# A graph network on one core: sixteen places instead of eight for the attention layers' gathered rows, and the first layer's result kept in DRAM for the residual mix

## The chip, the cores and the metric

The kernel runs on one core of one Trainium2 chip. The core has a matrix engine (TensorE, PE in the profile, with its weight loads as PEld), a vector engine (VectorE, DVE), an activation engine (ScalarE, ACT), a general engine that here writes the descriptors of indirect DMAs (GpSimd, POOL) and a queue engine that issues plain DMAs (SyncE, SP). The metric is the device time of one execution in microseconds (us). Before the change it is 12249.88 us, the median of 3 runs (12240.82 to 12254.65).

## The reference

Four graph blocks work on 3125 nodes of 128 features and 100,000 edges; each adds its result to `x`. The change touches only the last of them, five attention layers. `src` and `dst` there hold the 100,000 edges and one loop edge for each node:

```
def _gat_layer(x, src, dst, ea, W, We, a_src, a_dst, a_edge, b, n):
    h = x @ W
    e = ea @ We
    s = (h @ a_src)[src] + (h @ a_dst)[dst] + e @ a_edge
    s = leaky_relu(s, 0.2)
    smax = segment_max(s, dst, num_segments=n)
    ex = exp(s - smax[dst])
    denom = segment_sum(ex, dst, num_segments=n)
    alpha = ex / denom[dst]
    out = segment_sum(h[src] * alpha[:, None], dst, num_segments=n)
    return out + b

x0 = _gat_layer(x, ..., layer 0)
h = x0
for i in range(3):
    c = _gat_layer(h, ..., layer i + 1)
    beta = log(0.2 / (i + 1) + 1.0)
    h = 0.8 * c + 0.2 * x0
    h = (1.0 - beta) * h + beta * (h @ mid_ws[i])
    h = leaky_relu(h, 0.01)
return _gat_layer(h, ..., layer 4)
```

`x0`, the result of layer 0, comes back in layers 1 to 3. That is the residual mix.

## The kernel before, in words

The nodes stand in 25 blocks of 128 rows (`NB`), so a full set of node rows is a tile of 128 partitions by 3200 floats, 1600 KB. There are five such tiles, `X`, `H`, `AGG`, `TA` and `TB`, and a still larger one, `REC`. Before the attention layers the kernel has sorted all edges by destination into tiles of 128 edges, so that all edges of one tile end in one block of nodes. There are 832 tiles (`NT_D`), handled in groups of eight (`GT`): 104 groups a layer (`SG`).

An attention layer goes in this order.

1. **Dense product.** PE multiplies the node rows by the layer's weights in seven batches, DVE copies the products into `TA` (L1643), and SP stores `TA` in DRAM as `table` (L509). In layer 0 the rows come from `H`, later from `AGG`.
2. **Scores.** For each of the 104 groups SP loads one row of low digits from DRAM as 512 KB over all partitions (`lo_d`, L560, four places in `TA` and `TB`), DVE turns it into one-hot matrices (L1713), PE multiplies (L987, L990), and DVE picks the scores (L1730, L1733) into `t_alpha`. ACT copies a small operand for each group (L704).
3. **Softmax without its division.** Scores go through PE into a scanned layout, DVE runs segmented scans for the maximum (L1673 to L1683, buffers `sc_*` in `REC`), ACT takes the exponential (L706), PE turns the result back and DVE writes it to `t_alpha` (L1748).
4. **Aggregation** (`aggregate`, `weigh`, `gather_group`). For each group POOL issues eight indirect DMAs (L753), each of which fetches 128 rows of 512 bytes from `table`. DVE writes eight weighted one-hot matrices into `dw_ring` (L1328, two groups deep). PE multiplies each of the eight by a column of ones (L912) and by the gathered rows (L914) into PSUM.
5. DVE scales the sums (L1759 to L1767), adds the bias or, in layers 1 to 3, the mix tile `TB` (L1771), which `mix_in` (L1755) has written from `X0` after the last group's weights. In layers 1 to 3 a second dense product follows. After layer 0 DVE copies the result to `X0`, which is `H` (L1775).

The gathered rows go into a ring of eight places (`RR`): two in `row_ring`, three in `AGG`, three in `X`. A place holds one group. `idx_ring` has the row numbers of each place. ACT fills an `idx_ring` entry (`stage_group`, L645) once PE has finished the group that used the place before. ACT's program in a layer is: the copies of the dense product; `stage_group` for the first `RR` groups; the 104 small copies of the scores; the exponential; `stage_group` for all the other groups (`stage_rest`). POOL waits for a group's `idx_ring` entry and for the stored `table`. It has no other work in these layers. So in each layer the first eight groups are gathered while the scores are computed, and the other 96 groups from the time at which PE has finished the first one.

The loops over groups (`each_group`, `stage_rest`) are hardware loops whose body is `RR` groups long. What the order of the work hangs on is only semaphores: `tiles_done` (PE has finished a group; it begins at `RR`), `idx_staged` (ACT), `landed` of each place (the gathers), `weights_ready` (DVE).

Of the kernel before, what the change touches and what calls it, by code (L numbers as in the profile page):

```python
# [30 lines left out]
GT = 8  # L31
RR = 8
RS = 4
# [8 lines left out]
def ceil_to(x, m):  # L42
    return -(-x // m) * m


def build(nc, a, out):
# [16 lines left out]
    NT_D = ceil_to((ITEMS + NB * (P - 1)) // P, 2 * GT)  # L63
    NTB = ceil_to((E + NB * NB * (P - 1)) // P, 2 * RR * GT)
    NT_A = P * SCAN_C
# [11 lines left out]
    CT_B = NTB // CH_B  # L77
    assert PIECE * NPC == NB and CT_B % (RS * GT) == 0 and NTB % (RR * GT) == 0
    BLANK_W = 1248
# [4 lines left out]
    def scratch(name, shape, dt):  # L84
        return nc.dram_tensor(name, shape, dt, kind="Internal").ap()
# [12 lines left out]
    rel_d = scratch("rel_d", (P, NB * D), F32)  # L98
    x_d = scratch("x_d", (P, NB * D), F32)


# [22 lines left out]
    UN = 2 * LR  # L124
    assert SG % UN == 0 and SG % RR == 0

    with ExitStack() as ctx:
# [3 lines left out]
        def sem(name):  # L131
            return ctx.enter_context(nc.semaphore(name))
# [15 lines left out]
        REC = sb("REC", [P, NT_D, RW])  # L148
        X0 = H

# [97 lines left out]
        def scan_view(i):  # L248
            return recf[:, i * SQ:(i + 1) * SQ]
        sc_score, sc_fwd, sc_ends, sc_tot, sc_ex = (scan_view(i) for i in range(5))  # L250
        sc_neg, sc_keepf, sc_keepb, sc_end = (scan_view(i) for i in range(5, 9))
        assert 9 * SQ + 3 * NT_A // 2 + 3 * P // 2 <= NT_D * RW

        hd_tiles = recf[:, 9 * SQ:9 * SQ + 3 * NT_A // 2].bitcast(BF16).rearrange("p (k t) -> p k t", t=NT_A)
        hd_parts = recf[0:NB, 9 * SQ + 3 * NT_A // 2:9 * SQ + 3 * NT_A // 2 + 3 * P // 2].bitcast(BF16).rearrange(
            "b (k p) -> b k p", p=P)
        flat = lambda t: t[:].rearrange("p b d -> p (b d)")
# [69 lines left out]

        agg_rows, x_rows = (flat(t)[:, 0:3 * GT * D].rearrange("p (h j d) -> p h j d", h=3, d=D) for t in (AGG, X))
        rows_in = [row_ring[:, 0], row_ring[:, 1], agg_rows[:, 0], agg_rows[:, 1], agg_rows[:, 2]] + [x_rows[:, i] for i in range(3)]
        assert len(rows_in) == RR and 3 * GT <= NB  # L330

# [67 lines left out]
        x_wanted = sem("x_wanted")  # L399
        x_back = sem("x_back")  # L400
        layout_src = sem("layout_src")
        layout_done = sem("layout_done")
# [60 lines left out]
        def _(sp):  # L463
# [91 lines left out]
            for l in range(NL):  # L555
                store_table(l, TA)

                first = l * (SG + 1)
                def lo_group(g, place):
                    sp.dma_start(lo_ring[place], lo_d[bass.ds(g * GT * 2 * P, GT * 2 * P)].partition_broadcast(P)).then_inc(lo_landed[place], 16)  # L560
                sp.wait_ge(parts_ready, l + 1)
                sp.wait_ge(table_written, 16 * (l + 2))
                for g in range(LR):
                    lo_group(g, g)
                with sp.Fori(0, SG // LR - 1) as i:
                    for u in range(LR):
                        sp.wait_ge(oht_ready, i * LR + (first + u + 3))
                        lo_group(i * LR + (LR + u), u)
                sp.wait_ge(oht_ready, first + SG - 1)
                lo_group(SG, 0)  # L570
            sp.wait_ge(x_wanted, 1)
            sp.wait_ge(x_saved, 16)
# [8 lines left out]
        def _(act):  # L581
# [59 lines left out]
            def stage_group(k, i, u):  # L641

                g = pass_base[k] + u
                act.wait_ge(tiles_done, i * RR + (g + 1))
                nc.scalar.copy(idx_ring[:, u % RR, :],  # L645
                               t_src[:, bass.ds(i * (RR * GT) + u * GT, GT)]).then_inc(idx_staged, 1)

            def stage_rest(k):

                with act.Fori(0, PASS_GROUPS[k] // RR - 1) as i:  # L650
                    for u in range(RR):
                        stage_group(k, i, RR + u)

            def take_buckets(i, n0, pieces):
# [41 lines left out]
            for l in range(NL):  # L696
# [8 lines left out]
                act.wait_ge(exp_in, l + 1)  # L705
                nc.scalar.activation(sc_ex, sc_ex, ACT.Exp).then_inc(exp_out, 1)  # L706
                stage_rest(1 + l)
# [5 lines left out]
        def _(pool):  # L713
# [26 lines left out]
            for k in range(1 + NL):  # L740
                tab = table_r if k == 0 else table
                if k == 1:
                    pool.wait_ge(x_saved, 16)

                def gather_group(i, u):
                    place = u % RS if k == 0 else (pass_base[k] - pass_base[1] + u) % RR
                    pool.reg_add(group, group, 1)
# [17 lines left out]
        def _(pe):  # L765
# [133 lines left out]
            def aggregate(k):  # L899
# [4 lines left out]
                def multiply_group(i, u):  # L904
                    g = g0 + u
                    blocks = tile_blocks(pe, blk_d, i * (RR * GT // PACK) + u * GT // PACK)
                    pe.wait_ge(weights_ready, i * RR + (g + 1))
                    place = u % RR
                    swept = NTB // (RS * GT) if place < RS else 0
# [115 lines left out]
            for l in range(NL):  # L1025
# [6 lines left out]
                car += 2  # L1032
                to_tiles(lay + 1, sc_ex)
                lay += 2
# [6 lines left out]
        def _(v):  # L1041
# [589 lines left out]
            norm(6)  # L1631
            V.tensor_copy(sc_keepf, keep_b[:, 0])
            V.tensor_copy(sc_keepb, keep_b[:, 1])
            v.drain()
            V.tensor_scalar(sc_neg, sc_keepf, BIG, -BIG, ALU.mult, ALU.add)
            V.tensor_scalar(sc_end, sc_keepb, -1.0, 1.0, ALU.mult, ALU.add)
            v.drain().then_inc(dense_src, NBT)
# [33 lines left out]
            def segment_total(k, data, op0, op1, d0, keep_row, start):  # L1671
# [5 lines left out]
                v.drain()  # L1677
                V.tensor_tensor(sc_ends, sc_fwd, sc_end, ALU.mult)
                v.drain()
                V.tensor_tensor_scan(sc_tot[:, ::-1], sc_keepb[:, ::-1], sc_ends[:, ::-1], 0.0, ALU.mult, ALU.add)  # L1680
                v.drain()
                carry(k + 1, keep_rows[:, 2, :], sc_tot[:, 0:1], ALU.mult, ALU.add, 0.0, True)
                V.tensor_tensor_scan(sc_tot[:, ::-1], sc_keepb[:, ::-1], sc_ends[:, ::-1], carry_col[:], ALU.mult, ALU.add)  # L1683
                v.drain()

            lay, car = 3, 1
            for l in range(NL):
# [35 lines left out]
                with v.Fori(0, SG // UN) as i:  # L1723
                    for u in range(UN):
# [8 lines left out]
                        V.tensor_reduce(t_alpha[:, bass.ds(i * (UN * GT) + u * GT, GT)], pr_hi[:, h], AX_X, ALU.add)  # L1733
                v.drain()
                V.memset(t_alpha[:, NT_D:NT_A], 0.0)
                V.tensor_tensor(t_alpha[:, 0:NT_D], t_alpha[:, 0:NT_D], t_c[:, l, :], ALU.add)
# [6 lines left out]
                segment_total(car, sc_score, ALU.add, ALU.max, sc_neg, keep_rows[:, 0, :], -BIG)  # L1743
                V.tensor_tensor(sc_ex, sc_score, sc_tot, ALU.subtract).then_inc(exp_in, 1)
                v.wait_ge(exp_out, l + 1)
# [65 lines left out]
```

## Time and profile before

| | |
|---|---|
| median of 3 runs | 12249.88 us |
| profiled execution | 12227.68 us |
| its span, first to last instruction | 12225.8 us |
| mean granted TensorE clock | 0.614 |
| PE busy | 9047.0 us (74%) |
| POOL busy | 7470.3 us (61%) |
| DVE busy | 5055.2 us (41%) |
| ACT busy | 1107.0 us (9%) |
| indirect DMAs at L753 from `table` | 4160 (1560 + 1560 + 1040) |

A share of the span is an average over stages with different limits. The attention layers take the last part of the span, from about 5881 us on, and each of the five repeats the same stages at intervals of about 1274 us. "PE", "DVE" and so on are the time in which an engine executes; "issue" is time in which an engine waited for nothing that the profile shows; a name with q is that engine's sequencer.

### The profile page before, as it was taken

What the parts mean: (1) busy time and instruction counts of PE and PEld (TensorE: products, weight loads), DVE (VectorE), ACT (ScalarE), POOL (GpSimd) and SP (SyncE); (2) the same over time, 40 slices, a digit from 0 to 9 for tenths busy, and PEclk for the clock granted to TensorE, in tenths of its full rate; (3) what the DMA queues carried; (4) which work ended last, traced back from release to release, by engine and by line L of the source; (5) the groups of instructions that cost most, each with busy time, mean ns of one, the idle gap of its engine ahead of it and who ended that gap; (6) DMA issues with size and microseconds to landing.
All of it is one profiled execution on the core that took longest, in us unless ns stands there. A gap on an engine that the chain in (4) does not pass through costs nothing.

```text
span 12225.8 us, 232557 instructions
## 1 busy us (share of the span) xinstructions
PE 9047.0 (74%) x69511; PEld 8247.2 (67%) x69512; DVE 5055.2 (41%) x16207; ACT 1107.0 (9%) x4214; POOL 7470.3 (61%) x7201
## 2 busy tenths in 40 slices
PE   6666666664988899888677777777877687767776
PEld 5555555553887788888676667666766676667766
DVE  8655555555454344111632253224522362226222
ACT  0000000000134530000000000000000000000000
POOL 0588888886777667000267745775477547754776
PEclk6555555555999999999555555555555555555555
DMA  1333333332234431656611152114311241115111
GB/s 60 59 63 66 64 64 63 65 63 61 87 126 143 162 119 51 222 210 229 228 50 52 52 184 72 53 52 137 113 52 52 93 158 52 52 48 208 52 52 53
DMA packets 515912, 1175.32 MB, mean 96 GB/s; under 512 B 162488, under 2 KB 290659, under 8 KB 498514
## 3 DMA queue, kind: packets, MB, share of 16 engines
q1 hardware_dynamic: 280486, 791.36, 20.3%
q0 software_dynamic: 230240, 372.03, 12.1%
q10 hardware_dynamic: 5056, 10.16, 0.2%
q8 instruction: 86, 1.41, 0.0%
q14 instruction: 44, 0.36, 0.0%
HBM read 1021.47 MB, written 149.77 MB: 96 GB/s over the span
## 4 chain that ended last, share of the span: by engine, by line
POOL 49%; issue 20%; PE 16%; DVE 7%; DMA 4%; DVEq 2%; ACT 1%; POOLq 0%; ACTq 0%; SPq 0%
POOL AGG L753 14%; POOL X L753 11%; POOL row_ring L753 10%; POOL rec_b L730 7%; POOL rec_dst L730 7%; PE ps L963 6%; PE ps L942 3%; PE ps L940 2%; DMA TA<-lo_d 1%; PE ps L946 1%; DMA rec_dst<-rec_ring,pos_ring 1%; DVE dw_ring L1713 1%; PE ps L948 1%; PE ps L888 1%; DVEq L1732 1%
## 5 line engine op out<-in xcount | busy, mean ns | idle before, releaser
L912 PEld LDWEIGHTS ps<-ones_f,dw_ring 128*128 128x128 f32 x8320 | 2239.3, 329 | 1335.8 <-issue 1335.7
L912 PE MATMUL ps<-ones_f,dw_ring 128*128 128x1 f32 x8320 | 1828.6, 289 | 1208.6 <-DMA X<-table,idx_ring 480.9
L1328 DVE TENSOR_SCALAR dw_ring<-col_f,t_lo,t_alpha 128x128 f32<-128x128 f32 x4160 | 1138.2, 370 | 3672.8 <-PE ps L914 3670.6
L753 POOL DMA_INDIRECT row_ring<-table,idx_ring x1040 | 1001.8, 963 | 2310.9 <-DMA table<-TA 1300.8
L753 POOL DMA_INDIRECT X<-table,idx_ring x1560 | 1517.1, 973 | 475.5 <-issue 475.5
L753 POOL DMA_INDIRECT AGG<-table,idx_ring x1560 | 1506.8, 966 | 475.5 <-issue 475.2
L730 POOL DMA_INDIRECT rec_b<-rec_ring,pos_ring x800 | 1017.1, 1271 | 566.6 <-DVE pos_ring L1256 323.1
L833 PE MATMUL ps<-row_ring,dw_ring 125*128 125x150 f32 x1600 | 683.1, 529 | 875.2 <-ACT bkt_seen L614 859.3
L914 PE MATMUL ps<-X,dw_ring 128*128 128x128 f32 x3120 | 1208.0, 491 | 0.0
L914 PE MATMUL ps<-AGG,dw_ring 128*128 128x128 f32 x3120 | 1206.7, 491 | 0.0
L730 POOL DMA_INDIRECT rec_dst<-rec_ring,pos_ring x800 | 996.6, 1246 | 243.9 <-issue 235.9
L833 PEld LDWEIGHTS ps<-row_ring,dw_ring 125*128 125x128 f32 x1600 | 431.6, 331 | 899.3 <-ACT bkt_seen L614 883.1
L987 PE MATMUL ps<-hs_parts,dw_ring 128*128 128x25 bf16 x12480 | 705.0, 182 | 253.3 <-DVE dw_ring L1713 196.5
L753 POOL DMA_INDIRECT row_ring<-table_r,idx_ring x704 | 696.4, 989 | 318.7 <-issue 207.0
L987 PEld LDWEIGHTS ps<-hs_parts,dw_ring 128*128 128x128 bf16 x12480 | 657.7, 104 | 294.1 <-issue 294.0
L753 POOL DMA_INDIRECT AGG<-table_r,idx_ring x704 | 695.5, 988 | 261.3 <-issue 210.4
L914 PEld LDWEIGHTS ps<-X,dw_ring 128*128 128x128 f32 x3120 | 852.3, 333 | 0.0
L914 PEld LDWEIGHTS ps<-AGG,dw_ring 128*128 128x128 f32 x3120 | 851.3, 333 | 0.0
L914 PE MATMUL ps<-row_ring,dw_ring 128*128 128x128 f32 x2080 | 788.3, 482 | 0.0
L990 PE MATMUL ps<-hd_ring,dw_ring 128*128 128x25 bf16 x12480 | 704.8, 182 | 0.0
L990 PEld LDWEIGHTS ps<-hd_ring,dw_ring 128*128 128x128 bf16 x12480 | 654.7, 104 | 0.0
L963 PEld LDWEIGHTS ps<-H,REC 128*128 128x128 f32 x5000 | 562.0, 193 | 8.6 <-DMA REC<-adj 7.9
(422 smaller groups left out, 15291.9 us busy)
## 6 DMA issues: line engine op xcount, KB each, us to landing
REC<-adj SPq DMA_DIRECT2D x125, 1600.0 KB, 6.2
TB<-lo_d SPq DMA_DIRECT2D x265, 512.0 KB
TA<-lo_d SPq DMA_DIRECT2D x260, 512.0 KB
adj<-REC SPq DMA_DIRECT2D x125, 960.0 KB
TA<-rows_f SPq DMA_DIRECT2D x200, 500.0 KB, 5.0
TA<-rows_h SPq DMA_DIRECT2D x200, 250.0 KB, 5.4
AGG<-table,idx_ring POOLq DMA_INDIRECT x1560
X<-table,idx_ring POOLq DMA_INDIRECT x1560
```

The source lines that it names most:

```text
L730: pool.indirect_dma_start(rec, bass.IndirectOffsetOnAxis(ap=pos_ring[0:EP, h, j, k:k + 1], axis=0), rec_ring[0:EP, h, j, words], None).the ...
L753: pool.indirect_dma_start(rows_in[place][:, j, :], None, tab, bass.IndirectOffsetOnAxis(ap=idx_ring[:, place, j:j + 1], axis=0)).then_inc( ...
L833: nc.tensor.matmul(ps[:, 0, 0:6 * NB], oh_lo[:, h, j, :], oh7[:, h, j, 1:7, :].rearrange("p l c -> p (l c)"), start=False, stop=False, ski ...
L888: mm = nc.tensor.matmul(ps[:, 2 + u % 2, j * D:(j + 1) * D], xt_ring[:, t % 2, j * P:(j + 1) * P], w, start=(s == 0), stop=(s == len(sourc ...
L912: nc.tensor.matmul(psf[:, bass.ds(blocks[j] + W_SUM, 1)], dw_ring[:, u % 2, j, :], ones_f[:, 0:1], start=False, stop=False, skip_group_che ...
L914: mm = nc.tensor.matmul(psf[:, bass.ds(blocks[j] * D, D)], dw_ring[:, u % 2, j, :], rows_in[place][:, j, :], start=False, stop=False, skip ...
L940: nc.tensor.matmul(psf[:, bass.ds(((word >> 10) & 31) * D, D)], oh_src[:, j, :], rows_in[u % RS][:, j, :], start=False, stop=False, skip_g ...
L942: nc.tensor.matmul(psf[:, bass.ds(slot + SLOT, 2 * P)], oh_src[:, j, :], both[:, j].rearrange("p m c -> p (m c)"), start=False, stop=False ...
L963: mm = nc.tensor.matmul(acc[:, to * D:(to + 1) * D], piece[n % PR][:, s * P:(s + 1) * P], rows[:, of, :], start=False, stop=False, skip_gr ...
L987: nc.tensor.matmul(pg[:, j, 0:NB], oht_ring[:, h, j, 0, :], hs_parts[:, part, :], start=(part == 0), stop=False)
L990: mm = nc.tensor.matmul(pg[:, j, 0:NB], oht_ring[:, h, j, 1, :], hd_ring[:, h, part, j:j + 1].to_broadcast([P, NB]), start=False, stop=(pa ...
L1328: last = V.tensor_scalar(dw_ring[:, u % 2, j, :], col_f[:, 0:P], t_lo[:, tl], t_alpha[:, tl], ALU.is_equal, ALU.mult)
```

## The change

Three things. The ring gets sixteen places. The eight new ones are three in `H`, three behind the scan buffers in `REC`, one in `words_t` and one in `col_f`. Since 104 is no multiple of 16, a layer's groups now begin alternately at place 0 and place 8 (`ring_place`), and the loops run six times over sixteen groups with eight more groups written out behind them. To free `H`, the result of layer 0 is stored from `AGG` to a DRAM tensor `x0_d`, and SP loads it into `TB` in layers 1 to 3 once the scores are done; `mix_in` reads `TB` in place. To free room in `REC`, the scan buffers are cut from nine to six: several steps work in place.

```diff
-RR = 8
+RR = 16
...
+    x0_d = scratch("x0_d", (P, NB * D), F32)
...
+    def ring_place(k, u):
+        return (pass_base[k] - pass_base[1] + u) % RR
...
-        X0 = H
...
-        sc_score, sc_fwd, sc_ends, sc_tot, sc_ex = (scan_view(i) for i in range(5))
-        sc_neg, sc_keepf, sc_keepb, sc_end = (scan_view(i) for i in range(5, 9))
+        sc_score, sc_fwd, sc_tot, sc_neg, sc_keepb, sc_end = (scan_view(i) for i in range(6))
...
-        agg_rows, x_rows = (flat(t)[:, 0:3 * GT * D].rearrange("p (h j d) -> p h j d", h=3, d=D) for t in (AGG, X))
-        rows_in = [row_ring[:, 0], row_ring[:, 1], agg_rows[:, 0], agg_rows[:, 1], agg_rows[:, 2]] + [x_rows[:, i] for i in range(3)]
+        def three_places(t, at=0):
+            return [t[:, at + i * GT * D:at + (i + 1) * GT * D].rearrange("p (j d) -> p j d", d=D) for i in range(3)]
+        rows_in = ([row_ring[:, 0], row_ring[:, 1]] + three_places(flat(AGG)) + three_places(flat(X)) + three_places(flat(H))
+                   + three_places(recf, ring_at) + [t[:, at:at + GT * D].rearrange("p (j d) -> p j d", d=D) for t, at in ((words_t, 0), (col_f, P))])
...
                 lo_group(SG, 0)
+                if l == 0:
+                    sp.wait_ge(x0_ready, 1)
+                    sp.dma_start(x0_d, flat(AGG)).then_inc(x0_saved, 16)
+                elif l <= MID:
+                    sp.wait_ge(mix_wanted, l)
+                    sp.wait_ge(x0_saved, 16)
+                    sp.dma_start(flat(TB), x0_d).then_inc(mix_loaded, 16)
...
                 act.wait_ge(tiles_done, i * RR + (g + 1))
-                nc.scalar.copy(idx_ring[:, u % RR, :],
+                nc.scalar.copy(idx_ring[:, ring_place(k, u), :],
                                t_src[:, bass.ds(i * (RR * GT) + u * GT, GT)]).then_inc(idx_staged, 1)
...
                         stage_group(k, i, RR + u)
+                for u in range(PASS_GROUPS[k] // RR * RR, PASS_GROUPS[k]):
+                    stage_group(k, 0, u)
...
+                if k == 2:
+                    pool.wait_ge(x0_saved, 16)
...
-                    place = u % RR
+                    place = ring_place(k, u)
...
-            V.tensor_copy(sc_keepf, keep_b[:, 0])
             V.tensor_copy(sc_keepb, keep_b[:, 1])
-            v.drain()
-            V.tensor_scalar(sc_neg, sc_keepf, BIG, -BIG, ALU.mult, ALU.add)
-            V.tensor_scalar(sc_end, sc_keepb, -1.0, 1.0, ALU.mult, ALU.add)
+            V.tensor_scalar(sc_neg, keep_b[:, 0], BIG, -BIG, ALU.mult, ALU.add)
+            V.tensor_scalar(sc_end, keep_b[:, 1], -1.0, 1.0, ALU.mult, ALU.add)
...
-                V.tensor_tensor(sc_ends, sc_fwd, sc_end, ALU.mult)
+                V.tensor_tensor(sc_fwd, sc_fwd, sc_end, ALU.mult)
...
                 v.drain()
+                if 1 <= l <= MID:
+                    v.sem_inc(mix_wanted, 1)
                 V.memset(t_alpha[:, NT_D:NT_A], 0.0)
...
-                V.tensor_tensor(sc_ex, sc_score, sc_tot, ALU.subtract).then_inc(exp_in, 1)
+                V.tensor_tensor(sc_fwd, sc_score, sc_tot, ALU.subtract).then_inc(exp_in, 1)
...
-                    V.scalar_tensor_tensor(out=TB[:], in0=X0[:], scalar=ALPHA, in1=rows3(b3_mix[:, l]), op0=ALU.mult, op1=ALU.add)
+                    v.wait_ge(mix_loaded, 16 * l)
+                    V.scalar_tensor_tensor(out=TB[:], in0=TB[:], scalar=ALPHA, in1=rows3(b3_mix[:, l]), op0=ALU.mult, op1=ALU.add)
...
                 if l == 0:
-                    V.tensor_copy(X0[:], AGG[:])
+                    v.sem_inc(x0_ready, 1)
```

The number of tiles in the sort's tables (`NTB`) was a multiple of `2 * RR * GT` and is now one of `4 * RS * GT`; both are 128, so it stays as it was. The passes ahead of the attention layers keep their ring of four (`RS`).

## Rows read from the trace of the kernel before

**Rows 1.** The page, chain that ended last: shares of the span by engine, by line.

```profile
POOL 49%; issue 20%; PE 16%; DVE 7%; DMA 4%; DVEq 2%; ACT 1%; POOLq 0%; ACTq 0%; SPq 0%
POOL AGG L753 14%; POOL X L753 11%; POOL row_ring L753 10%; POOL rec_b L730 7%; POOL rec_dst L730 7%; PE ps L963 6%; PE ps L942 3%; PE ps L940 2%; DMA TA<-lo_d 1%; PE ps L946 1%; DMA rec_dst<-rec_ring,pos_ring 1%; DVE dw_ring L1713 1%; PE ps L948 1%; PE ps L888 1%; DVEq L1732 1%
```

**Rows 2.** Waits, 5700 to 12225 us: us in total, times, longest.

```profile
DVE dw_ring L1328 <- PE ps L914: 3670.6, 510, 8.2
...
POOL row_ring L753 <- ACT idx_ring L645: 697.3, 9, 142.5
```

**Rows 3.** POOL's timeline: start, us, line, what, idle before it and releaser.

```profile
7174.86 0.94 POOL L753 DMA_INDIRECT row_ring<-table,idx_ring  x1 [55.38 <-DMA table<-TA]
...
7268.61 1.44 POOL L753 DMA_INDIRECT X<-table,idx_ring  x1 [0.30 <-issue]
7406.32 1.02 POOL L753 DMA_INDIRECT row_ring<-table,idx_ring  x1 [136.27 <-ACT idx_ring L645]
...
8046.35 0.95 POOL L753 DMA_INDIRECT X<-table,idx_ring  x1 [0.30 <-issue]
8047.60 1.04 POOL L753 DMA_INDIRECT row_ring<-table,idx_ring  x1 [0.30 <-issue]
...
8369.86 0.95 POOL L753 DMA_INDIRECT X<-table,idx_ring  x1 [0.30 <-issue]
```

**Rows 4.** Windows, two of five aggregations: stretch, length, busy us, clock, DMA share, GB/s.

```profile
7406.00:8377.00 971.00, 730.01 (x3284) 705.18 (x3285) 226.73 (x816) 18.73 (x95) 730.70 (x768) 0.50 0.19 52
...
11234.00:12205.00 971.00, 733.11 (x3293) 708.48 (x3292) 222.92 (x815) 18.73 (x95) 728.06 (x768) 0.50 0.19 52
```

**Rows 5.** ACT's timeline in layer 1's aggregation, early and later.

```profile
7514.55 0.20 ACT L645 COPY idx_ring<-t_src 128x8 uint32 x1 [6.64 <-PE ps L914]
7521.36 0.20 ACT L645 COPY idx_ring<-t_src 128x8 uint32 x1 [6.62 <-PE ps L914]
...
7575.94 0.20 ACT L645 COPY idx_ring<-t_src 128x8 uint32 x1 [9.88 <-PE ps L914]
7585.82 0.20 ACT L645 COPY idx_ring<-t_src 128x8 uint32 x1 [9.68 <-PE ps L914]
7595.98 0.20 ACT L645 COPY idx_ring<-t_src 128x8 uint32 x1 [9.97 <-PE ps L914]
```

**Rows 6.** Windows inside layer 1's scores, with and without gathers; then the scans.

```profile
7181.00:7271.00 90.00, 68.88 (x2304) 65.44 (x2304) 76.92 (x191) 9.88 (x47) 71.07 (x60) 0.50 0.96 323
...
7286.00:7364.00 78.00, 62.62 (x2097) 59.55 (x2098) 69.01 (x176) 9.18 (x44) 0.00 (x0) 0.50 0.83 297
...
7372.00:7400.00 28.00, 6.37 (x22) 3.82 (x23) 19.78 (x30) 0.95 (x1) 0.00 (x0) 0.50 0.00 0
```

**Rows 7.** DVE's timeline: end of the scores and first weights, layer 1.

```profile
7372.77 0.11 DVE L1735 MEMSET t_alpha<- 128x64 f32 x1
...
7398.78 4.19 DVE L1328 TENSOR_SCALAR dw_ring<-col_f,t_lo,t_alpha 128x128 f32<-128x128 f32 x16 [0.43 <-issue]
```

**Rows 8.** ACT's timeline between the dense product and the scores.

```profile
7165.79 0.89 ACT L645 COPY idx_ring<-t_src 128x8 uint32<-128x8 uint32 x8
7176.17 0.38 ACT L704 COPY hd_ring<-REC 128x24 bf16 x2 [9.50 <-DVEq L1705]
```

**Rows 9.** DVE's timeline: the conversions, and the copy after layer 0.

```profile
5879.02 0.63 DVE L1632 CAST REC<-keep_b 128x896 f32<-128x896 bf16 x1
...
7138.01 1.83 DVE L1775 COPY H<-AGG 128x3200 f32<-128x3200 f32 x1
7139.76 0.68 DVE L1643 COPY TA<-ps 128x512 f32<-128x512 f32 x1
7144.24 0.69 DVE L1643 COPY TA<-ps 128x512 f32<-128x512 f32 x1 [3.80 <-PE ps L891]
```

**Rows 10.** The page, DMA issues: KB each, median us from issue to landing.

```profile
x_d<-X SPq DMA_DIRECT2D x1, 1600.0 KB, 5.9
TB<-x_d SPq DMA_DIRECT2D x1, 1600.0 KB, 6.5
```

**Rows 11.** Chain in order of time, layer 0's end and layer 1's scores.

```profile
7118.53 2.42 DMA X<-table,idx_ring
...
7203.07 6.75 DMA TB<-lo_d
```

More of the change, by code:

```diff
@@ L63, in build @@
     NT_D = ceil_to((ITEMS + NB * (P - 1)) // P, 2 * GT)
-    NTB = ceil_to((E + NB * NB * (P - 1)) // P, 2 * RR * GT)
+    NTB = ceil_to((E + NB * NB * (P - 1)) // P, 4 * RS * GT)
     NT_A = P * SCAN_C
@@ L77, in build @@
     CT_B = NTB // CH_B
-    assert PIECE * NPC == NB and CT_B % (RS * GT) == 0 and NTB % (RR * GT) == 0
+    assert PIECE * NPC == NB and CT_B % (RS * GT) == 0 and NTB % (RS * GT) == 0
     BLANK_W = 1248
@@ L124, in build @@
     UN = 2 * LR
-    assert SG % UN == 0 and SG % RR == 0
+    assert SG % UN == 0 and SG > RR and RR % 2 == 0
+    def ring_place(k, u):
+        return (pass_base[k] - pass_base[1] + u) % RR
     with ExitStack() as ctx:
@@ L249, in scan_view @@
             return recf[:, i * SQ:(i + 1) * SQ]
-        sc_score, sc_fwd, sc_ends, sc_tot, sc_ex = (scan_view(i) for i in range(5))
-        sc_neg, sc_keepf, sc_keepb, sc_end = (scan_view(i) for i in range(5, 9))
[L252 to L256, printed above, removed]
+        sc_score, sc_fwd, sc_tot, sc_neg, sc_keepb, sc_end = (scan_view(i) for i in range(6))
+        hd_at = 6 * SQ
+        ring_at = hd_at + 3 * NT_A // 2 + 3 * P // 2
+        assert ring_at + 3 * GT * D <= NT_D * RW
+        hd_tiles = recf[:, hd_at:hd_at + 3 * NT_A // 2].bitcast(BF16).rearrange("p (k t) -> p k t", t=NT_A)
+        hd_parts = recf[0:NB, hd_at + 3 * NT_A // 2:ring_at].bitcast(BF16).rearrange("b (k p) -> b k p", p=P)
         flat = lambda t: t[:].rearrange("p b d -> p (b d)")
@@ L326, in build @@
         relr = xt_ring[0:EP].rearrange("p h c -> p (h c)")[:, 0:R // EP * D].rearrange("p (t d) -> p t d", d=D)
-        agg_rows, x_rows = (flat(t)[:, 0:3 * GT * D].rearrange("p (h j d) -> p h j d", h=3, d=D) for t in (AGG, X))
-        rows_in = [row_ring[:, 0], row_ring[:, 1], agg_rows[:, 0], agg_rows[:, 1], agg_rows[:, 2]] + [x_rows[:, i] for i in range(3)]
-        assert len(rows_in) == RR and 3 * GT <= NB
+        def three_places(t, at=0):
+            return [t[:, at + i * GT * D:at + (i + 1) * GT * D].rearrange("p (j d) -> p j d", d=D) for i in range(3)]
+        rows_in = ([row_ring[:, 0], row_ring[:, 1]] + three_places(flat(AGG)) + three_places(flat(X)) + three_places(flat(H))
+                   + three_places(recf, ring_at) + [t[:, at:at + GT * D].rearrange("p (j d) -> p j d", d=D) for t, at in ((words_t, 0), (col_f, P))])
+        assert len(rows_in) == RR and 3 * GT <= NB and P + GT * D <= NTB
         lo_ring = [t[:, o:o + GT * P].bitcast(BF16) for t, o in
@@ L400, in build @@
         x_back = sem("x_back")
+        x0_ready = sem("x0_ready")
+        x0_saved = sem("x0_saved")
+        mix_wanted = sem("mix_wanted")
+        mix_loaded = sem("mix_loaded")
         layout_src = sem("layout_src")
@@ L705, in _ @@
                 act.wait_ge(exp_in, l + 1)
-                nc.scalar.activation(sc_ex, sc_ex, ACT.Exp).then_inc(exp_out, 1)
+                nc.scalar.activation(sc_fwd, sc_fwd, ACT.Exp).then_inc(exp_out, 1)
                 stage_rest(1 + l)
@@ L743, in _ @@
                     pool.wait_ge(x_saved, 16)
+                if k == 2:
+                    pool.wait_ge(x0_saved, 16)
                 def gather_group(i, u):
-                    place = u % RS if k == 0 else (pass_base[k] - pass_base[1] + u) % RR
+                    place = u % RS if k == 0 else ring_place(k, u)
                     pool.reg_add(group, group, 1)
@@ L1032, in _ @@
                 car += 2
-                to_tiles(lay + 1, sc_ex)
+                to_tiles(lay + 1, sc_fwd)
                 lay += 2
@@ L1677, in segment_total @@
                 v.drain()
-                V.tensor_tensor(sc_ends, sc_fwd, sc_end, ALU.mult)
+                V.tensor_tensor(sc_fwd, sc_fwd, sc_end, ALU.mult)
                 v.drain()
-                V.tensor_tensor_scan(sc_tot[:, ::-1], sc_keepb[:, ::-1], sc_ends[:, ::-1], 0.0, ALU.mult, ALU.add)
+                V.tensor_tensor_scan(sc_tot[:, ::-1], sc_keepb[:, ::-1], sc_fwd[:, ::-1], 0.0, ALU.mult, ALU.add)
                 v.drain()
                 carry(k + 1, keep_rows[:, 2, :], sc_tot[:, 0:1], ALU.mult, ALU.add, 0.0, True)
-                V.tensor_tensor_scan(sc_tot[:, ::-1], sc_keepb[:, ::-1], sc_ends[:, ::-1], carry_col[:], ALU.mult, ALU.add)
+                V.tensor_tensor_scan(sc_tot[:, ::-1], sc_keepb[:, ::-1], sc_fwd[:, ::-1], carry_col[:], ALU.mult, ALU.add)
                 v.drain()
```

## The prediction

> **What bounds the kernel now.** I began with the page's chain of waits. POOL has 49% of it, more than any other engine, and the three largest lines are L753, the gathers into `AGG`, `X` and `row_ring`, with 35% together [rows 1]. PE is busy longer than POOL, so the share of busy time would point to the wrong engine.
>
> The waits over the attention layers say who waits there. DVE stands idle for PE at the weights (3670.6 us), and POOL waited 697.3 us in all for `idx_ring`, with 142.5 us as the longest, so about 139 us in each of five layers [rows 2]. That wait is what the change is about, so POOL's timeline comes next. In layer 1 POOL starts when the table is stored, at 7174.86, and issues 64 gathers, the last at 7268.61. Then its eight places are full and it stands idle for 136.27 us. From 7406.32 to 8369.86 it issues the other 768 without a stop [rows 3]. That is (8369.86 - 7406.32) / 767 = 1.256 us a gather. Layers 1 to 3 hold one gather of 4 us; in layer 0 and layer 4 the same quotient is 1.253. I take 1.253, so 10.02 us for a group of eight.
>
> The windows show that all aggregations are alike: 971 us with 768 gathers in layer 1 and in layer 4, PE at 75% [rows 4]. PE could be faster. ACT refills an `idx_ring` entry each time PE finishes a group. Early in the aggregation these refills come every 6.83 us (7514.55 to 7521.36), which is PE at its own pace over groups that have landed. Later they come every 10.0 us (7575.94, 7585.82, 7595.98), which is POOL's pace [rows 5]. The granted clock is 0.50, the 1.2 GHz level, in both aggregations, so the 6.83 us already belong to the slow level and there is no slower one to fall to [rows 4]. So an aggregation lasts as long as POOL needs for the 96 groups that it could not gather ahead.
>
> **The change part by part.**
>
> *Eight more groups ahead.* With sixteen places 128 gathers can go out during the scores, and 88 groups are left in place of 96. This takes 64 x 1.253 = 80.2 us from POOL's work after the resume, in each layer, 401 us in five. It is a gain only if four things hold.
>
> First, the 128 gathers must be through before the resume. Beside the scores a gather took (7268.61 - 7174.86) / 63 = 1.49 us [rows 3], so 128 take 190 us and end at 7365. POOL resumes at 7406 [rows 3]: 41 us to spare.
>
> Second, PE must not become the bound. All 104 groups at 6.83 us are 710 us; POOL's 88 are 88 x 10.02 = 882 us. PE eats its lead at 10.02 - 6.83 = 3.19 us a group. With some 3 us for the landing, it catches up after about (15 x 10.02 - 3) / 3.19 = 46 groups, and POOL sets the end again.
>
> Third, DVE's weights must keep up: 16 single matrices took 4.19 us, so 2.1 us a group, under PE's 6.83 [rows 7].
>
> Fourth, ACT must be able to stage sixteen groups before the scores need it. The eight copies took 0.89 us and ACT was then idle for 9.50 us [rows 8]. Eight more copies fit, at no cost; without that cover they would cost 0.9 us a layer.
>
> *Slower scores.* The scores lie on the path: nothing in the aggregation starts before them. With gathers beside them PE had 2304 matmuls in 90 us, and without 2097 in 78 us. A group has 48, so that is 90 / 48 = 1.875 us against 78 / 43.7 = 1.785 us, with a DMA share of 0.96 against 0.83 [rows 6]. Now the gathers last until 7365 and the scores until 7372.77 [rows 7], so about 52 more groups run at the slower pace: 52 x 0.09 = 4.7 us a layer. I take 4.9 for the tail that moves with them, 24.5 us in five. Bounds: 0, if the first half was slow because the pipeline was filling; 15 us a layer, 0.29 us a group, if the DMA share leaves no room and the effect is three times as large.
>
> *The result of layer 0 in DRAM.* The copy to `X0` goes: 1.83 us. The first product was copied right behind it at 7139.76, but the second only at 7144.24 after 3.80 us of waiting for PE [rows 9], so PE sets that stage and the copy lay beside it. I take 0, with 1.8 us as the most it can give. The store of 1600 KB is issued at the same place. A like store took 5.9 us to land [rows 10], and SP has nothing to do until the next table, some 35 us later. POOL's new wait on this store in layer 1 stands ahead of gathers that wait for that table anyway. The three loads into `TB` are issued at the end of the scores. A like load took 6.5 us [rows 10], and the stretch of the scans has a DMA share of 0.00 [rows 6]. `mix_in` needs it some 970 us later. On SP's queue only the next layer's table store stands behind these waits, also 970 us later. All of this is 0; without its cover it would be 6.5 us in three layers, 20 us.
>
> *Scan buffers.* One conversion of 0.63 us before the dense product of layer 0 goes, on the path [rows 9]: -0.6 us. The steps in place have the same sizes as before: 0.
>
> *Sum.* -401 + 24.5 - 0.6 = -377 us. From the profiled execution's 12227.68 us this gives 11850.6 us. The median of the runs is 22.2 us above the profiled execution, so in terms of the median: **11873 us**.
>
> *A rule that speaks against it.* The loops' bodies double, from 64 to 128 gathers on POOL. In the trace the jump back to the loop's start lies between the gather into `X` at 8046.35 and the one into `row_ring` at 8047.60, 1.25 us apart as any other two [rows 3]. The jump costs nothing that can be seen with bodies of eight groups. The Trainium skill ("Runtime: NRT & Kernel Launch", section "Instruction fetch mechanics") says that a taken branch whose target lies outside the two pages held has to fetch its target first. By that rule longer bodies could begin to stall where the short ones did not; that is a rival below.
>
> **The rivals.**
>
> *A. The scores are not slowed further.* For it: the first stretch after the start waits for the first loads (6.75 us for one in the chain [rows 11]), and this weighs in the 90 us window. Against it: the DMA share is higher all through that window. The time is 11873 - 24.5 = 11849 us.
>
> *B. The scores are slowed three times as much*, up to 15 us a layer, 50 us above the forecast: 11923 us. For it: 0.96 of the DMA share is near its end [rows 6]. Against it: the first half of the scores ran with exactly this load and shows 0.09 us.
>
> *C. A stall at each jump back.* The jumps are in POOL's loop, six a layer, 30 in all. As a price I take what one small transfer from DRAM takes to land, 2.42 us in the chain [rows 11], as a fetch of code is one too. On PE and DVE it is hidden under POOL's pace; on POOL it adds up: 30 x 2.42 = 73 us, so 11946 us. Against it: POOL's body is mostly 64 gathers and becomes 128, still a short program, and today's jump costs nothing.
>
> *D. The change doesn't do what it says*: the groups 9 to 16 are not issued until PE frees places. For it: POOL's order hangs on ACT's order, and ACT does nothing for POOL between the first copies and the exponential. Against it: `tiles_done` starts at `RR`, so it starts at sixteen, and ACT stages `RR` groups in the first loop. The time is within 0.2% of before, 12250 us.
>
> *E. Slower: the loads of `lo_d` fall behind.* The scores need 104 rows of 512 KB, with four under way. One takes 6.75 us to land [rows 11], so four give 1.69 us a group, close under the 1.785 measured. If the gathers of the second half delayed these loads so that only two made progress at a time, the pace would be 6.75 / 2 = 3.4 us, and 52 groups would take 52 x (3.4 - 1.785) = 84 us more. That is more than the 80 us gained, and with the slower pace the first half would not escape either: 104 x 1.6 = 168 us a layer, less 80, times five is +440 us, so 12690 us. It turns the sign where the second half's pace passes 1.785 + 80 / 52 = 3.3 us. Against it: the first half with the same gathers ran at 1.875.
>
> **How the numbers follow.** Forecast 0.66, A 0.17, B 0.08, C 0.04, D 0.02, E 0.03. The forecast's own range is 11855 to 11895. With A on one side and B and part of C on the other, and some 10 us for the place of the median, the range is 11835 to 11925. A measurement of this kernel can tell 0.2%, 24.5 us, from no change. Forecast, A, B and C are all faster by far more: 0.95. D is no change: 0.02. E is slower: 0.03.
>
> **What would show it.** In POOL's timeline of each layer: 128 gathers on end after the table, an idle wait of about 45 us instead of 136, then 704 gathers in 882 us. In the windows: aggregations of 891 us instead of 971, with PE at its own pace of 6.83 us for about 46 groups instead of 20, and the clock still 0.50. In the scores: the DMA share at 0.95 up to their end, and a layer's scores about 5 us longer. The scans, from the last score to the first weights, unchanged at 26 us [rows 7]. The forecast is wrong if the wait before the resume stays over 100 us (D), if a score group takes over 2.1 us (B, E), if gaps appear after every 128 gathers (C), or if PE never waits for a gather in the second half of an aggregation, which would mean that PE has become the bound.

## The result, and the profile after

The changed kernel takes **11875.58 us**, the median of 4 runs (11866.07 to 11884.31), against 12252.26 us before (12240.82 to 12259.31). The ratio is 0.9693, with a 95% interval of 0.9676 to 0.9710. The forecast was 11873 us. That the two are 3 us apart is partly luck: the gain is 377 us by these medians, 353 us between the two profiled executions and 363 us when the kernel was run again (further down), and the terms of the sum were off by more than 3 us.

The page of the changed kernel, with the rows that answer to [rows 1], and its two instruction queues (packets, MB, share):

```profile
span 11872.6 us, 231631 instructions
...
q8 instruction: 253, 4.15, 0.1%
q14 instruction: 83, 0.68, 0.0%
...
POOL 45%; PE 22%; issue 18%; DMA 7%; DVE 6%; DVEq 2%; ACT 1%; POOLq 0%; ACTq 0%; SPq 0%
```

POOL is still the largest part of the chain, but with 45% where it had 49%, and PE's part grew from 16% to 22%: over its longer lead PE is what comes last. The page of before had 86 packets on q8; now there are 253. I had no term for that.

POOL's timeline in layer 1 of the changed kernel, to set against [rows 3] (start, us, line, what, idle before it and what ended it):

```profile
7113.62 0.95 POOL L773 DMA_INDIRECT H<-table,idx_ring  x1 [55.72 <-DMA table<-TA]
...
7295.19 1.44 POOL L773 DMA_INDIRECT X<-table,idx_ring  x1 [0.30 <-issue]
...
7350.68 1.01 POOL L773 DMA_INDIRECT H<-table,idx_ring  x1 [54.05 <-ACT idx_ring L661]
...
8235.72 0.94 POOL L773 DMA_INDIRECT col_f<-table,idx_ring  x1 [0.30 <-issue]
```

The first stretch holds 128 gathers, (7295.19 - 7113.62) / 127 = 1.43 us each. POOL then waits 54 us where it waited 136. The second stretch holds 704 gathers in 885.0 us, where before 768 took 963.5.

Windows of the changed kernel over two aggregations, to set against [rows 4], and over the first and second half of layer 1's scores, to set against [rows 6] (busy us of PE, PEld, DVE, ACT, POOL with instruction counts, then clock, DMA share, GB/s):

```profile
7351.00:8242.00 891.00, 720.10 (x3280) 702.31 (x3280) 225.15 (x813) 17.16 (x87) 671.34 (x704) 0.50 0.19 53
10960.00:11851.00 891.00, 722.73 (x3285) 705.05 (x3286) 222.91 (x813) 17.18 (x87) 669.06 (x704) 0.50 0.18 53
7119.00:7209.00 90.00, 67.73 (x2269) 64.43 (x2269) 77.99 (x189) 9.89 (x47) 71.10 (x63) 0.50 0.95 325
7211.00:7301.00 90.00, 68.23 (x2289) 64.84 (x2285) 77.89 (x190) 9.89 (x47) 67.34 (x61) 0.50 0.94 320
```

An aggregation is 80 us shorter in all layers. The scores now have gathers beside them in both halves: 2269 and 2289 matmuls in 90 us are 1.90 and 1.89 us a group.

Where the time went, in the two profiled executions (us, summed over the five layers; each is a difference of two starts in a timeline):

| stage | before | after | difference | forecast |
|---|---|---|---|---|
| from the resume to the last gather | 4814.6 | 4421.2 | -393.4 | -401 |
| from the issue of the table's store to the last score | 1032.2 | 1060.6 | +28.4 | +24.5 |
| from the last score to the resume | 172.3 | 178.0 | +5.7 | 0 |
| from the last gather to the next table's store, or to the end | 291.3 | 288.7 | -2.6 | 0 |
| all ahead of layer 0's table store | 5915.5 | 5924.2 | +8.7 | -0.6 |
| whole span | 12225.8 | 11872.6 | -353.2 | -377 |

The stages ahead of the attention layers are the same code but for one conversion, and their length moves by itself: the profiled executions of the nine runs below put layer 0's table store anywhere from 5909.6 to 5935.0 us. The profiled execution of before was also a low one. So the profiles say 353 us and the medians 377 us.

### The profile page after: what moved, and what is told of

Read it like the earlier page. It is cut to its first block, busy times and chain, and to the rows that moved or that the text cites. A ratio compares the mean times of both kernels' runs of the same rounds, so it can differ in the third digit from the quotient of the medians.

```text
span 11872.6 us, 231631 instructions
## 1 busy us (share of the span) xinstructions
PE 9003.4 (76%) x69500; PEld 8245.0 (69%) x69512; DVE 5066.0 (43%) x16205; ACT 1103.0 (9%) x4214; POOL 7562.1 (64%) x7201
## 4 chain that ended last, share of the span: by engine, by line
POOL 45%; PE 22%; issue 18%; DMA 7%; DVE 6%; DVEq 2%; ACT 1%; POOLq 0%; ACTq 0%; SPq 0%
POOL AGG L773 7%; POOL rec_b L748 7%; POOL rec_dst L748 7%; POOL row_ring L773 6%; PE ps L983 6%; POOL X L773 5%; POOL REC L773 4%; POOL H L773 4%; PE ps L934 4%; PE ps L962 3%; DMA TB<-lo_d 2%; DMA TA<-lo_d 2%; PE ps L960 2%; POOL col_f L773 2%; DMA rec_dst<-rec_ring,pos_ring 2%
## 5 line engine op out<-in xcount | busy, mean ns | idle before, releaser
L773 POOL DMA_INDIRECT row_ring<-table,idx_ring x528 | 518.1, 981 | 1480.2 <-DMA table<-TA 1162.9
L773 POOL DMA_INDIRECT H<-table,idx_ring x768 | 753.0, 981 | 467.9 <-issue 231.7
L773 POOL DMA_INDIRECT AGG<-table,idx_ring x792 | 783.7, 990 | 241.4 <-issue 241.4
L773 POOL DMA_INDIRECT X<-table,idx_ring x792 | 781.5, 987 | 241.4 <-issue 241.4
L773 POOL DMA_INDIRECT REC<-table,idx_ring x768 | 755.1, 983 | 234.2 <-issue 233.5
L934 PE MATMUL ps<-X,dw_ring 128*128 128x128 f32 x1584 | 613.3, 491 | 0.0
L934 PE MATMUL ps<-AGG,dw_ring 128*128 128x128 f32 x1584 | 613.3, 491 | 0.0
L934 PE MATMUL ps<-REC,dw_ring 128*128 128x128 f32 x1536 | 594.7, 491 | 0.0
L934 PE MATMUL ps<-H,dw_ring 128*128 128x128 f32 x1536 | 590.8, 488 | 0.0
```

The lines of the kernel that those rows point to most:

```text
L773: pool.indirect_dma_start(rows_in[place][:, j, :], None, tab, bass.IndirectOffsetOnAxis(ap=idx_ring[:, place, j:j + 1], axis=0)).then_inc( ...
L934: mm = nc.tensor.matmul(psf[:, bass.ds(blocks[j] * D, D)], dw_ring[:, u % 2, j, :], rows_in[place][:, j, :], start=False, stop=False, skip ...
```

## The experiments

### The ring cut back to eight, the other edits kept

```diff
-RR = 16
+RR = 8
...
+        rows_in = rows_in[:RR]
```

> The changed kernel with its ring cut back to the old eight places: the DRAM copy of layer 0's result and the smaller scan buffers alone. Theory (the gain is gathers issued ahead, nothing else): as before the change, 12252 us, within 5 us, since those edits were priced at -0.6 us. Rival (part of the 377 us came from the freed DVE copy, the in-place scan steps or the other places): 12252 less that part, so clearly below 12227. Rival (the DRAM traffic costs something): up to 20 us above, 12272. Code for POOL's loop is as short as before, so the instruction queue should move about 1.4 MB again and not the 4.15 MB of the changed kernel.

Measured: 12233.07 us against 12231.77 for the kernel before, run beside it, ratio 1.0003 (0.9993 to 1.0012). The DRAM copy, the dropped DVE copy and the smaller scan buffers together are worth nothing that can be measured. The whole gain is the ring's. The instruction queue q8 is back at 86 packets and 1.41 MB. (All later ratios are to the kernel before as it was run beside them; its median was 12231.8 to 12234.6 us there, some 20 us lower than in the first comparison.)

### Twelve, eighteen and twenty places

```diff
-RR = 16
+RR = 12
...
+        rows_in = rows_in[:RR]
```

```diff
-RR = 16
+RR = 20
...
+        early = sb("early", [P, 11 * D])       # w0, w_self, w_neigh, b0, b1, gamma, beta, kern are parts of it
+        a_both = sb("a_both", [P, 2 * NL * D]) # a_src and a_dst
...
+        rows_in += [place_at(flat(TA)[:, 2 * GT * P:3 * GT * P]), place_at(xt_ring[:].rearrange("p h c -> p (h c)")),
+                    place_at(early[:, 0:GT * D]), place_at(a_both[:, 0:GT * D])]
```

Eighteen places are the first two of these four.

> The changed kernel with twelve places (the eight old ones, three in H, one in REC). Theory (each group ahead takes 10.02 us from POOL's work after the resume and costs the scores some 0.7 us): four groups more than before in five layers, 4 x 47 = 188 us, so 12252 - 188 = 12064 us, and half of the way to sixteen. Rival (the gain has a threshold, as PE must have the lead to run at its own pace): not half way, nearer to one of the ends, 12250 or 11876. The wait of POOL before the resume should be about 90 us.

> Eighteen places: one more in the part of TA that the loads leave free and one in xt_ring. 144 gathers ahead. At 1.49 us a gather about 137 fit beside the scores; the last ones run beside the scans. Theory (POOL's time after the resume sets the aggregation): 86 groups late instead of 88, 2 x 10.02 x 5 = 100 us less than the changed kernel with nothing more paid in the scores, 11775 us. Rival (gathers beside the scans hold up DVE's two-input steps and scans, some 3 us each as the one beside mix_in did): up to 4 x 3 us a layer back, 11835 us. Rival (with longer bodies PE's 1.9 us stop at the jump back grows and is no longer hidden): no gain over 11876.

> Twenty places: two more in weight and bias tiles that are dead by then. 160 gathers ahead: about 137 beside the scores, 23 beside the 36 us up to the resume at 1.25 us each, 29 us, so POOL is just done. Theory: 84 groups late, 4 x 10.02 x 5 = 200 us less than the changed kernel, 11676 us, with POOL's wait before the resume down to 5 to 15 us. Rival (the scans pay for it, 12 us a layer): 11736 us. Rival (the longer loop body makes PE stop at every jump, 1.9 us or more, five times a layer): hidden under POOL's pace as long as PE's 104 x 6.83 = 710 us plus the stops stay under 84 x 10.02 = 842 us, so it should cost nothing; if it costs, above 11700 with gaps in ACT's refills in the part where POOL is the bound.

Measured:

| places | median us | ratio to before (95%) | scores from the table's store, mean us | POOL idle before the resume |
|---|---|---|---|---|
| 8 | 12233.1 | 1.0003 (0.9993 to 1.0012) | 205.2 | 140 |
| 12 | 12049.4 | 0.9845 (0.9829 to 0.9862) | 208.5 | 96 |
| 16 | 11875.6; again 11869.0 | 0.9693; again 0.9703 | 212.1; 211.2 | 54; 50 |
| 18 | 11771.9 | 0.9630 (0.9614 to 0.9646) | 213.0 | 38 |
| 20 | 11679.0 | 0.9551 (0.9535 to 0.9567) | 211.6 | 10 |

(The idle times are those of layer 1.)

From eight to sixteen places the medians fall by 183.7 and then by 180.4 us for four places each, so 45.5 us a place. From sixteen to twenty it is 190.0 us, 47.5 us a place. (Both take the second median of sixteen, 11869.0 us.) My figure of 12064 us for twelve was counted from 12252 us; counted from 12231.8 us it is 12044, and 12049.4 was measured. There is no threshold. The scores stop getting slower at sixteen, because by then gathers run beside them to their end. Places 17 to 20 are filled beside the scans, and these were not held up visibly: the rival that the scans pay 12 us a layer would have given 11736 us, and from the last score to the resume the five layers took 173.3 us, within the 171.6 to 178.8 us of eight and twelve places.

POOL's timeline in layer 1 with twenty places:

```profile
7285.42 0.94 POOL L774 DMA_INDIRECT AGG<-table,idx_ring  x1 [0.30 <-issue]
7296.41 1.00 POOL L774 DMA_INDIRECT AGG<-table,idx_ring  x1 [10.04 <-ACT idx_ring L662]
```

160 gathers are out, and only 10 us are left to wait. In layer 2 it is 3 us, and 28 us in all five layers. From here on a larger ring has next to nothing to win: POOL works almost without a stop from the stored table to the last gather. At 11679.0 us this version is the fastest of those that compute the whole result.

### The changed kernel once more

> The changed kernel once more, unaltered, on the same chip as the next two, to see how far its gain repeats: the medians gave 376.7 us of gain, the two profiled executions 353.2 us. Theory (the profiled execution of before was a low one by some 20 us): a ratio of about 0.9693 again. Rival (the gain is really 353 us and the runs of before were high): 0.9711.

Measured: 11868.95 us against 12232.31, ratio 0.9703 (0.9687 to 0.9719). The gain is 363.4 us here and 376.7 us in the first comparison; the two intervals overlap. The ratios of both my readings, 0.9693 and 0.9711, lie inside this interval, so the run doesn't decide between them: by the medians the gain is some 360 to 380 us.

### Nothing gathered ahead

```diff
+                if k >= 1:
+                    pool.wait_ge(exp_in, k)
```

> The changed kernel in which POOL waits in each layer for the scores and the scans to be done before its first gather, so that nothing is gathered ahead and nothing runs beside the scores. Theory, by the two terms of the sum: 16 groups late again, 16 x 10.02 x 5 = 802 us more than the changed kernel, less the scores' slowdown, which is then gone altogether: the scores of a layer should take about 194 us from the stored table where the changed kernel has 205 and the one before 199. 11876 + 802 - 5 x 11 = 12620 us. Rival (the scores' slowdown comes from the start of the loads, not from gathers): the scores stay at about 199 to 205 us, and the time is 12670 us.

Measured: 12536.06 us, ratio 1.0250 (1.0233 to 1.0267), 667 us above the changed kernel of the same series, not the 744 that I had added up. Two windows in this kernel's layer 1 scores, with no gather beside them:

```profile
7244.50:7334.50 90.00, 72.98 (x2448) 69.47 (x2448) 80.07 (x202) 10.52 (x50) 0.00 (x0) 0.50 0.85 301
...
7270.00:7360.00 90.00, 72.66 (x2434) 68.98 (x2432) 80.47 (x204) 10.73 (x51) 0.00 (x0) 0.50 0.85 300
```

2434 matmuls are 50.7 groups, 1.775 us a group, and a layer's scores took 200.4 us from the table's store. With 64, 96, 128 and 144 gathers ahead it was 205.2 to 206.4, 208.5, 211.2 to 212.1, and 213.0. So each gather beside the scores costs them about 0.085 us. My 194 us for scores without gathers was too low, and 200.4 us lies among the rival's 199 to 205. But the start of the loads is not the cause: the first of the two windows begins 13.5 us after the table's store was issued, as the first window of [rows 6] does, and holds 2448 matmuls, where that one holds 2304 with gathers. My figure for the whole was wrong in another place too. POOL was released by the step ahead of the exponential, 6143.20 us in layer 0, and not by PE's first group: it had a head start of some 14 us a layer that I hadn't counted.

### Short rows

```diff
-                            rows_in[place][:, j, :], None, tab,
+                            rows_in[place][:, j, 0:D // 4] if k else rows_in[place][:, j, :], None,
+                            tab.rearrange("n (a c) -> (n a) c", c=D // 4) if k else tab,
...
+            V.memset(words_t[:], 0.0)
```

A gather leaves out three quarters of each row, so the sums are not the reference's. `words_t`, one of the places, is cleared once at the start.

> The changed kernel with the same number of gathers in the attention layers, each of the same 128 rows, but 128 bytes of each row in place of 512 (so the sums there are made from other numbers and its output is not the reference's). POOL issues the same instructions; the DMA engines move a quarter. It tells what slows the scores. Theory (the gathers' bytes fill the DMA engines, whose share is 0.95 beside the loads, and the loads come later): scores of 195 to 197 us a layer instead of 205, and the time about 40 us below the changed kernel, 11840. Rival (POOL's descriptor writing holds up DVE, or DVE's waits do not depend on the bytes): scores of 205 us as before, 11876 us. In both the aggregation keeps POOL's 10.02 us a group; if it gets shorter, then the gathers' pace was set by bytes and not by POOL.

Measured: 11836.99 us (2 runs), ratio 0.9676 (0.9657 to 0.9695), 32 us below the changed kernel of the same series. A window in the scores of layer 1:

```profile
7125.00:7215.00 90.00, 70.55 (x2366) 67.01 (x2363) 79.38 (x198) 10.32 (x49) 71.96 (x60) 0.50 0.91 296
```

1.826 us a group, and 205.6 us for a layer's scores. That is in the middle: 200.4 us without gathers, 205.6 with short ones, 211.7 with full ones. About half of the slowdown goes with the bytes. The other half stays with the same number of gathers and of descriptors; whether DVE, the DMA engines or the queue pays for it isn't told by this run, and it stays open. The aggregation's pace didn't change: 704 gathers had a mean of 1.254 to 1.258 us as before. So the bytes don't set that pace. With a DMA share of 0.19 in the aggregation and 0.30 us of "issue" between two gathers, it is POOL's own issue.

### Half the gathers, with eight and with sixteen places

```diff
-                    for j in range(GT):
+                    for j in range(0, GT, 2 if k else 1):
...
-                    pe.wait_ge(landed[place], i * (16 * GT) + 16 * GT * ((g - pass_base[1]) // RR + 1 + swept))
+                    pe.wait_ge(landed[place], i * (8 * GT) + 8 * GT * ((g - pass_base[1]) // RR + 1 + 2 * swept))
...
+            V.memset(words_t[:], 0.0)
```

In the attention layers every second gather is left out, so the sums are not the reference's. For eight places `RR` and `rows_in` are cut back as above.

> The changed kernel cut back to eight places, in which POOL gathers only every second tile of a group in the attention layers; PE multiplies all eight, four of them with rows left in the place from earlier, so its output is not the reference's. POOL then needs 5.0 us a group and PE 6.83, so PE sets the aggregation. It is the control for the next run. Theory: an aggregation of 104 x 6.83 = 710 us plus some 8 in place of 971, the scores 2 to 3 us shorter: 12232 - 5 x 255 = 10955 us, within 30 us. Rival (POOL isn't what bounds the aggregation of the kernel before): little moves.

> The same half gathers with sixteen places and so with loop bodies of sixteen groups. PE sets the aggregation in both, so gathers ahead are worth nothing, and what the longer bodies cost is laid open. In the changed kernel's trace PE makes stops of 1.9 us at some of its jumps back, 16 groups apart, which POOL's pace hid. Theory (the stop comes with the longer body at the jump back): 5 to 6 jumps a layer at 1.9 us in those layers where the trace showed it, so +20 to +57 us, and 32 more gathers beside the scores at 0.085 us each, 2.7 us a layer, +13 us: 33 to 70 us above the run before. Rival (the stops come from something else, a late gather or weights of DVE's): +13 us only. If sixteen places were good for PE by themselves, it would be below the run before.

Measured: 10871.14 us with eight places and 10919.94 us with sixteen. With POOL relieved the longer ring is slower by 49 us by the medians, inside the 33 to 70 expected. Eight places ran 84 us below my figure for them, so that one was out by more than the 30 us I had allowed; an aggregation, from the last score to the sums, took 737.6 us, where 718 and the scans of 26 had been my count, and the scores were 3 us shorter. I had added up 255 us a layer where it was 1006.7 - 737.6 = 269.1 (1006.7 us is the same interval in the run with eight places and all gathers).

ACT's timeline with sixteen places: the refills that follow PE's groups, in layer 0, layer 1 and layer 2:

```profile
6277.14 0.20 ACT L661 COPY idx_ring<-t_src 128x8 uint32 x1 [6.63 <-PE ps L934]
6288.56 0.20 ACT L661 COPY idx_ring<-t_src 128x8 uint32 x1 [11.22 <-PE ps L934]
...
7280.73 0.20 ACT L661 COPY idx_ring<-t_src 128x8 uint32 x1 [6.63 <-PE ps L934]
7289.59 0.20 ACT L661 COPY idx_ring<-t_src 128x8 uint32 x1 [8.66 <-PE ps L934]
...
8300.99 0.20 ACT L661 COPY idx_ring<-t_src 128x8 uint32 x1 [6.63 <-PE ps L934]
8307.83 0.20 ACT L661 COPY idx_ring<-t_src 128x8 uint32 x1 [6.64 <-PE ps L934]
```

and PE's timeline at the same two places of layers 0 and 1:

```profile
6281.23 0.58 PE L932 MATMUL ps<-ones_f,dw_ring 128*128 128x1 f32 x2 [4.21 <-issue]
...
7282.26 0.58 PE L932 MATMUL ps<-ones_f,dw_ring 128*128 128x1 f32 x2 [1.65 <-issue]
```

Every sixteenth group, five times a layer, the interval is longer than 6.83 us: by 4 to 5 us in layer 0, by 1.8 to 2.4 in layers 1 and 4, not at all in layers 2 and 3. PE's idle time there is "issue": it waited for nothing that the profile shows. With eight places no interval in any layer is odd. From the last score to the sums the layers took 22.1, 9.8, 2.9, -0.1 and 10.1 us more than with eight places, 44.8 us in all, and the scores 3.6 us a layer, 18 us. That makes 63 us; the two spans are 67.4 us apart and the medians 49. The profiled execution with sixteen places was the slowest of its four, by 24 us.

So the longer loop bodies do cost something on PE, at the jump back to the loop's start. The same program text stands in all five layers at different addresses, and that layers differ fits a matter of where the code lies. The packets of the instruction queue q8 show more. With sixteen places, over the first 670 us from the resume in each of the five layers (packets, MB, share):

```profile
q8 instruction: 51, 0.84, 0.5%
...
q8 instruction: 52, 0.85, 0.5%
...
q8 instruction: 8, 0.13, 0.1%
...
q8 instruction: 7, 0.11, 0.1%
...
q8 instruction: 52, 0.85, 0.5%
```

In layers 0, 1 and 4, those with the stops, the code is fetched again in every round of the loop; in layers 2 and 3, those without, it is fetched once. With eight places the same stretches have 3 packets in every layer. In each of the fifteen stops a q8 packet starts within 1.1 us of the stop's beginning, and another had started 3 us ahead of it. So the stop comes with the repeated fetch of the loop's code. That PE waits for this one packet is inferred from the times; no run lengthened or removed the fetch by itself.

The Trainium skill ("Runtime: NRT & Kernel Launch", section "Instruction fetch mechanics") says that a taken branch whose target isn't in the current window of two pages forces a fetch of the target page before the engine goes on; a page there is 16 KiB. The traces agree with the kind of stop, but not with two pages as the limit on PE. In layer 2 six packets of 16 KB start between 8204.6 and 8288.5 us, 16.8 us apart, while PE needs 6.83 us a group, so a body of eight groups takes about 3.3 packets, an estimate from these rows. It is longer than two, and it never stopped.

## Why the prediction was right, point by point

The mechanism was the one forecast, and the gathers ahead are nearly the whole gain. The term that was mis-sized is the slowdown of the scores, and the interval before the resume, which I had put at 0, moved.

- **The bound.** POOL's issue after the resume sets the aggregation. Three runs bear it out: each place moved the time by 45 to 48 us; a quarter of the bytes left the pace at 1.25 us; half the gathers took the pace of a group down to PE's 6.83 us.
- **Eight more groups ahead, -401 us.** Measured -393.4 us. The count was right, the mean of a gather was 1.258 us where I had used 1.253. I took the figure of the two layers without the mix step for all five; the quotient 1.256 of layer 1 stood in the same paragraph. The 4 us gather beside the mix is in layers 1 to 3 and is spread over fewer gathers now.
- **The four conditions.** The gathers ahead took 1.43 to 1.49 us each and ended before the resume, with 50 to 55 us to spare where I said 41. PE ran at its own 6.83 us for 42 to 44 groups, forecast 46 (last refill at that pace at 7653.75 in layer 1), and then waited for gathers again. DVE and ACT kept up.
- **The scores, +24.5 us.** This is the term that was mis-sized: +28.4 us between the two first profiles, and 6.0 us a layer, +30, between the kernel with eight places and the second profile of sixteen. I had read the cost from two windows of the kernel before, 0.09 us a group. The window without gathers was good (1.785 against 1.775), but the one with gathers gave 1.875 where the changed kernel has 1.89 and 1.90. One window of 90 us wasn't enough. Short rows took back about half of the slowdown, so what the other half is stays open.
- **From the last score to the resume, 0 us.** It was +5.7 us, which I had said would be unchanged. This interval is about 33.5 or about 36.8 us, layer by layer and run by run, in both kernels (36.75 in layer 4 of before). Two windows of the changed kernel, over the first group in layer 2 and in layer 3:

```profile
8549.00:8556.00 7.00, 5.78 (x38) 4.20 (x36) 4.66 (x20) 0.20 (x1) 0.13 (x1) 0.85 0.00 0
9750.00:9758.00 8.00, 8.00 (x38) 8.00 (x39) 2.35 (x11) 0.20 (x1) 0.39 (x1) 0.50 0.01 3
```

  With a granted clock of 0.85 the first group is done 3 us sooner than with 0.50, the 1.2 GHz level. Which one a layer gets changed from run to run; in the changed kernel three layers had the slow one, in the one before only layer 4. The second profile of sixteen had two. It is noise as far as these runs show, not an effect of the ring.
- **The result of layer 0 in DRAM and the scan buffers, -0.6 us.** The run with eight places is 1.3 us the other way, with an interval of -0.07 to +0.12%. That fits, but a term of 0.6 us is too small to be told from 0.
- **The place of the median.** I added the 22.2 us between the profiled execution and the median of before, and this happened to close the gap to the first comparison. In the profiles the gain is 353 us, in the second comparison 363 us. The sum of -377 was 4 to 7% too large by these, from the three terms above and the 8.7 us ahead of the attention layers, which come and go.

The rivals: A (scores not slowed) fell, they were slowed by more than I forecast. B fell with it on the other side. D and E are excluded by the timeline. C was half right in a way that I hadn't thought of. I looked for the stall on POOL, whose gathers show no gap after the jumps, and wrote that on PE it would be hidden under POOL's pace. It is on PE that the stall appeared, and in the changed kernel it was hidden. The count of C was off as well: a loop of six rounds jumps back five times a layer, 25 in all and not 30.

## What to carry to other kernels

When one engine's issue rate bounds a stage and it stood idle just ahead of it, count what it can do in the idle time. Each unit moved there is worth its issue time until the idle time is used up, here at twenty places. Price the work that goes on beside it from more than one window, with and without the neighbour, as that is the term that is easy to size too small. A loop body that grows may begin to stall at its jump where the shorter one did not, and this doesn't show in the time as long as another engine is the bound; look at the intervals over one period of the loop, and at the packets of the instruction queue over one stretch of it.

## What the runs showed of the hardware that I had not expected

With half the gathers, PE stopped for 1.4 to 4.3 us at the jump back of a loop with a body of sixteen groups, in three of five layers, and never with a body of eight. In these three layers q8 fetched 51 or 52 packets in 670 us, in the other two 7 or 8. The packets on that queue over the whole kernel were 86 with eight places, 110 with twelve, 253 with sixteen, 322 with eighteen and 319 with twenty.

A gather of a quarter of the bytes took POOL as long to issue as a full one. Beside the scores it even took longer, 1.50 to 1.55 us against 1.43 to 1.49, while the scores themselves ran faster. Beside the scans, in the run with twenty places, some gathers took 1.7 to 2.2 us, and the scans took no longer.
